# Two-layer 3x3 convolution on one core: statistics sums moved from VectorE to ScalarE's accumulator, and an opening chain with fewer steps

## The diff under test

- `by_act(b, n)` names the chunks (n = 1, 2, 4, 5, ... 28 of image 0, 19 in number; n = 1 and 2 of every other image) whose statistics are no longer read by VectorE. There ScalarE writes the high part with a sum into `act_sum`, and a second pass over the same PSUM chunk squares it with another sum; its elements go, as bf16, where `lo1` afterwards writes the low part. `act_part` turns the two sums into one more count, mean and deviation entry for the aggregation.
- In image 0 `lo1` is issued one chunk later, before `lo0`. In other images `hi1` of such a chunk is issued before `hi0`, `lo1` before `lo0`, and `weights1` moves from n = 0 to n = 1.
- In the opening chain, steps on separate columns are merged by broadcast, constant factors are folded into tables, steps that depend on nothing recent no longer wait for the one before, and sines and cosines of the multiples come from ScalarE with scale and bias for each partition instead of recurrences on VectorE.
- The first image's weights are loaded by two queues, 8 loads on the SyncE one and 4 on the GpSimd one; the first four `pad` and `lo0` run ahead of `weights0`. ScalarE no longer waits for the last step of the chain ahead of its first `hi0`; that step is ahead of the `lo0` calls on VectorE.
- GpSimd's `row_ends` moves behind the Newton steps and `alpha`.

```diff
-PARTS = [(0, 10), (10, 20), (20, NFULL - 1)]
-PART_AT = CB * (NFULL - 1) * 6
-STATS = PART_AT + 3 * len(PARTS) + (CB + 1) * 6
+TAIL0 = NFULL - 3
+PARTS = [(0, 10), (10, 20), (20, TAIL0)]
+
+
+def by_act(b, n):
+
+    return n < TAIL0 and (n % 3 != 0 if b == 0 else 0 < n < 3)
+
+
+def dve_chunks(b, lo, hi):
+
+    return [n for n in range(lo, hi) if not by_act(b, n)]
+
+
+def act_chunks(b):
+
+    return [n for n in range(TAIL0) if by_act(b, n)]
+
+
+PART_AT = CB * 6 * max(len(dve_chunks(b, 0, TAIL0)) for b in range(2))
+TAIL_AT = PART_AT + 3 * (len(PARTS) + 1)
+STATS = TAIL_AT + CB * 6 * (NFULL - TAIL0) + 6
+NACT = max(len(act_chunks(b)) for b in range(2))
...
+                if by_act(b, n):
+
+                    k = act_chunks(b).index(n)
+                    nc.scalar.activation(x1[:, 0, at_:at_ + CH], psum_of(JOB0[g], CH), ACT.Identity,
+                                         scale=gnp[:, 5, b:b + 1], accum_out=act_sum[:, 0, k:k + 1])
+                    nc.scalar.activation(x1[:, 1, at_:at_ + CH].bitcast(BF16), psum_of(JOB0[g], CH), ACT.Square,
+                                         scale=gnp[:, 5, b:b + 1], accum_out=act_sum[:, 1, k:k + 1]
+                                         ).then_inc(hi1_ready, 1)
+                    return
...
-            act.wait_ge(zve, Z_COSARG)
-            nc.scalar.activation(zc[:, 248:256], zc[:, 240:248], ACT.Sin).then_inc(zac, 1)
-            act.wait_ge(zve, Z_PHASE)
-            nc.scalar.activation(zc[:, 272:288], zc[:, 256:272], ACT.Sin).then_inc(zac, 1)
+            nc.scalar.activation(zc[:, 232:240], zc[:, 224:232], ACT.Tanh, bias=zc[:, 188:189]).then_inc(zac, 1)
+            act.wait_ge(zac, 3)
+            nc.scalar.activation(zc[:, 248:256], zc[:, 232:240], ACT.Sin, bias=c("quarter"), scale=math.pi / 4
+                                 ).then_inc(zac, 1)
+            act.wait_ge(zac, 4)
+            trig = c("trig", 2 * K3)
+            for k in range(2):
+                nc.scalar.activation(zc[0:2 * K3, 256 + 8 * k:264 + 8 * k], zc[0:2 * K3, 248:256], ACT.Sin,
+                                     bias=trig[:, 2 * k + 1:2 * k + 2], scale=trig[:, 2 * k:2 * k + 1]).then_inc(zac, 1)
...
-            act.wait_ge(zve, Z_S)
             for g in range(NX):
                 hi0(g)
             for g in range(ALL + LAG):
+                early = g < ALL and g >= NCH and by_act(*divmod(g, NCH))
+                if early:
+                    hi1(g)
                 if g + NX < ALL:
                     hi0(g + NX)
-                if g < ALL:
+                if g < ALL and not early:
                     hi1(g)
...
-            load_weights(0)
+            load_weights(sp, 0, ((1, 0), (1, 1)), w_in)
...
-            pool.wait_ge(zdma, 16)
+            pool.wait_ge(zdma, 16 * 4)
+            load_weights(pool, 0, ((0, 0), (0, 1)), w_soft)
...
-                row_ends(b)
                 pool.wait_ge(seeded, b + 1)
                 for turn in range(3):
                     link(G.tensor_scalar(stat["h"], stat["y"], stat["half"], stat["y"], ALU.mult, ALU.mult))
                     link(G.tensor_scalar(stat["y"], stat["h"], 1.5, stat["y"], ALU.add, ALU.mult))
                 G.tensor_scalar(stat["alpha"], stat["y"], X1S, gnp[:, 4, b:b + 1], ALU.mult, ALU.mult
                                 ).then_inc(alpha_ready, 1)
+                row_ends(b)
...
+            def go(ins):
+
+                count[0] += 1
+                ins.then_inc(zve, 1)
+                return count[0]
...
+            def newton(inv, std, var, tmp):
+
+                link(V.reciprocal(inv, std))
+                link(V.tensor_tensor(tmp, inv, inv, ALU.mult))
+                link(V.scalar_tensor_tensor(tmp, tmp, -0.5, var, ALU.mult, ALU.mult))
+                link(V.scalar_tensor_tensor(inv, tmp, 1.5, inv, ALU.add, ALU.mult))
...
+            at(link(V.tensor_tensor(wa, by_form(inv), rw[:, :].unsqueeze(1).to_broadcast([C, B, 3]), ALU.mult)), Z_WA)
...
+            after_act(3)
+            go(V.tensor_tensor(ztb, by_image(cf), by_tap(c("u", n2)), ALU.mult))
+            after_act()
+            link(V.tensor_tensor(zub, by_image(sf), by_tap(c("v", n2)), ALU.mult))
+            at(link(V.tensor_tensor(ztb, ztb, zub, ALU.add)), Z_T)
+            for g in range(NX):
+                pad(g)
...
+                b, n = divmod(g, NCH)
+                if by_act(b, n):
+                    ve.sem_inc(summed, 1)
+                    return
...
-                    ve.wait_ge(w_in, 16 * 12 * (b + 1))
+                    ve.wait_ge(w_in, 16 * (12 * b + 8))
+                    if b == 0:
+                        ve.wait_ge(w_soft, 16 * 4)
...
+            def act_part(b):
+
+                some = len(act_chunks(b))
+                count = float(CH * some)
+                triple = stats[:, PART_AT + 3 * len(PARTS):TAIL_AT]
+                bound = gnp[:, 4, b:b + 1]
+                if b < 2:
+                    V.memset(triple[:, 0:1], count)
+                k1 = post(V.tensor_reduce(stat["S"], act_sum[:, 0, 0:some], AX.X, ALU.add))
+                k2 = post(V.tensor_reduce(stat["SS"], act_sum[:, 1, 0:some], AX.X, ALU.add))
+                after(k1)
+                k3 = post(V.tensor_scalar(triple[:, 1:2], stat["S"], bound, 1.0 / (HS * count), ALU.mult, ALU.mult))
+                after(k2)
+                post(V.tensor_scalar(stat["SS"], stat["SS"], bound, bound, ALU.mult, ALU.mult))
+                after(k3)
+                k4 = post(V.tensor_scalar(stat["S"], triple[:, 1:2], triple[:, 1:2], -count, ALU.mult, ALU.mult))
+                after(k4)
+                after(post(V.tensor_scalar(triple[:, 2:3], stat["SS"], 1.0 / (HS * HS), stat["S"], ALU.mult, ALU.add)))
...
-            for k, (lo, hi) in enumerate(PARTS):
-                post(V.memset(stats[:, PART_AT + 3 * k:PART_AT + 3 * k + 1], float(CH * (hi - lo))))
-            after(steps[0])
             for g in range(NX):
-                pad(g)
+                lo0(g)
             for part in range(4):
                 weights0(0, part)
-            for g in range(NX):
-                lo0(g)
             pad(NX)
...
+                elif b == 0:
+
+                    if n > 0:
+                        lo1(g - 1)
+                    lo0(g + NX)
+                    if n == NFULL - 1:
+                        lo1(g)
+                elif by_act(b, n):
+                    if n == 1:
+                        weights1(b - 1)
+                    lo1(g)
+                    if g + NX < ALL:
+                        lo0(g + NX)
                 else:
                     if g + NX < ALL:
                         lo0(g + NX)
                     lo1(g)
-                    if n == 0 and b > 0:
-                        weights1(b - 1)
                 for k, (_, hi) in enumerate(PARTS):
                     if n == hi:
-                        after(part_sums(k))
+                        part_sums(b, k)
+                if n == (TAIL0 + 1 if b == 0 else 5):
+                    act_part(b)
...
-Z_MOM = Z_SUMS + 4 + 2
-Z_VAR = Z_MOM + 5
-Z_WA = Z_VAR + 5 + 4 + 3
-Z_FORMS = Z_WA + 1 + 6 + 1
-Z_BNVAR = Z_FORMS + 2 + 2 + 3 + 2 + 3 + 2 + 2
-Z_ANGLE = Z_BNVAR + 5 + 1 + 3 + 1
-Z_COSARG = Z_ANGLE + 1
-Z_PHASE = Z_COSARG + 2
-Z_T = Z_PHASE + 10 + 6 + 3
+Z_MOM = Z_SUMS + 5
+Z_VAR = Z_MOM + 4
+Z_WA = Z_VAR + 4 + 1
+Z_FORMS = Z_WA + 3 + 4 + 1
+Z_BNVAR = Z_FORMS + 3 + 10
+Z_ANGLE = Z_BNVAR + 4 + 3
+Z_T = Z_ANGLE + 3
```

More of the change, by code:

```diff
@@ L1 @@
+import math
 from contextlib import ExitStack
@@ L63 @@
 _FIRST = [("mask_g", 128), ("fold", 16), ("rep", 128), ("pair", 16), ("id16", 16),
-          ("ones", 128), ("u", 9), ("v", 9), ("cm", 4), ("sm", 3), ("image", 8)]
+          ("ones", 128), ("u", 9), ("v", 9), ("trig", 4), ("quarter", 1), ("image", 8)]
 def places(table):
@@ L119, in conv_program @@
         gnp = sb("gnp", [P, 6, B])
+        act_sum = sb("act_sum", [P, 2, NACT])
         sm = sb("sm", [P, 40])
@@ L177, in conv_program @@
         w_in = sem("w_in")
+        w_soft = sem("w_soft")
         pad_done = sem("pad_done")
@@ L217, in taps_out, with load_weights @@
                               ).then_inc(signal, 16)
+        def load_weights(eng, b, groups, signal):
+            for half, r in groups:
+                for ci in range(2):
+                    g = ((half * 2 + r) * 2 + ci) * C
+                    for rows, m in (((r, 4), 0),) if half == 0 else (((2 + r, 2), 0), ((r, 2), 128)):
+                        eng.dma_start(w32[g:g + C, m:m + 64 * rows[1]].rearrange("c (a m) -> c a m", m=64),
+                                      taps[b, :, rows[0]:rows[0] + rows[1], ci:ci + 4, :].rearrange(
+                                          "c a q o -> c a (q o)")).then_inc(signal, 16)
         def reads(n):
@@ L632, in at @@
[L632 to L706, removed]
@@ L707, in _ @@
-            link(V.tensor_reduce(zm, ob(qs), AX.X, ALU.add))
-            link(V.tensor_scalar(zm, zm, 1.0 / B, None, ALU.mult))
-            for k in range(3):
```

(161 more changed lines are left out.)

70 lines of the change are left out of this document (12 added, 58 removed).

## The computation

```python
# x: (8, 16, 512, 512) float32
def _gn(v, G=8, eps=1e-5):
    g = v.reshape(B_, G, C_ // G, H_, W_)
    m = jnp.mean(g, axis=(2, 3, 4), keepdims=True)
    s = jnp.var(g, axis=(2, 3, 4), keepdims=True)
    return ((g - m) / jnp.sqrt(s + eps)).reshape(v.shape)

# layer 0: input = _gn(x)
z = jnp.einsum('bchw,oc->bohw', x, rot_w) + rot_b[None, :, None, None]
mu = jnp.mean(z, axis=(0, 2, 3), keepdims=True)
var = jnp.mean((z - mu) ** 2, axis=(0, 2, 3), keepdims=True)
z = (z - mu) * lax.rsqrt(var + BN_EPS)
z = z * bn_gamma[None, :, None, None] + bn_beta[None, :, None, None]
angle = jnp.sum(jnp.mean(z, axis=(2, 3)), axis=1, keepdims=True)
angle = jnp.tanh(angle) * (jnp.pi / 4)
cos_theta = jnp.cos(angle)[:, 0]
phase = jnp.exp(-2j * jnp.pi * (cos_theta[:, None, None, None] * fsum))
w_rot = (w_fft_real + 1j * w_fft_imag)[None] * phase[:, None, None]
rotated = jnp.fft.ifftn(w_rot, axes=(-3, -2, -1)).real
w2d = rotated[:, :, :, K // 2, :, :]        # a 16x16x3x3 filter for each image
# 3x3 convolution of each image with its own filter, zero padding 1

# layer 1: input = _gn(x); a circular 3x3 convolution, written with fft2, of 16 to 16 channels

x = x + layer0(_gn(x))
x = x + layer1(_gn(x))
```

## Where the time went without the edit

| | before |
|---|---|
| median of 3 runs | 1844.71 us |
| profiled execution, its time | 1844.59 us |
| its span | 1842.8 us |
| TensorE busy | 1667.6 us (90%) |
| VectorE busy | 1430.5 us (78%) |
| ScalarE busy | 1136.3 us (62%) |
| GpSimd busy | 123.6 us (7%) |
| mean granted TensorE clock | 0.968 |

### One profiled run, no edit

How to read it: one execution, slowest core, us unless ns; L and a number is a source line. 1 busy time by engine, 2 the same in 40 slices (tenths; PEclk the granted TensorE clock), 3 DMA queues, 4 the chain that set the end, 5 groups by cost and what they waited for, 6 DMA issues and landing times.

```text
span 1842.8 us, 65260 instructions
## 1 busy us (share of the span) xinstructions
PE 1667.6 (90%) x29275; PEld 1428.3 (78%) x29275; DVE 1430.5 (78%) x2222; ACT 1136.3 (62%) x944; POOL 123.6 (7%) x357
## 2 busy tenths in 40 slices
PE   6878888367669999999999999999999999999899
PEld 5777888233346667998899799979997999799755
DVE  6989999579987878888788878787878887787500
ACT  6887888235546665666566566656665666566444
POOL 0000000110020002001000200020002000100100
PEclk9999999789989999999999999999999999999999
DMA  9999999144446655666566656556665666566245
GB/s 386 421 421 422 421 422 422 69 126 132 120 121 205 202 198 183 210 204 197 187 203 200 202 182 213 198 181 211 204 199 184 205 206 200 182 204 199 105 181 203
DMA packets 101974, 411.57 MB, mean 223 GB/s; under 512 B 17139, under 2 KB 19688, under 8 KB 85352
## 3 DMA queue, kind: packets, MB, share of 16 engines
q1 hardware_dynamic: 101064, 407.88, 63.0%
q0 software_dynamic: 672, 0.08, 0.1%
HBM read 271.82 MB, written 136.07 MB: 221 GB/s over the span
## 4 chain that ended last, share of the span: by engine, by line
PE 65%; DVE 19%; DMA 6%; issue 5%; POOL 3%; ACT 1%; SPq 1%; DVEq 0%; POOLq 0%; ACTq 0%
PE ps L385 33%; PE ps L378 30%; DVE x L599 6%; DMA x<-x_pix 5%; DVE stats L866 3%; DVE nat L818 3%; DVE x L831 3%; POOL x L526 1%; ACT x L454 1%; POOL sm L571 1%; PE ps L329 0%; POOL sm L570 0%; POOL x L529 0%; PE ps L330 0%; DVE stats L899 0%
## 5 line engine op out<-in xcount | busy, mean ns | idle before, releaser
L378 PE MATMUL ps<-nat,wc 64*64 64x512 f16 (+1 forms) x12480 | 1271.9, 382 | 73.2 <-DVE nat L818 40.8
L385 PE MATMUL ps<-x,wc 64*64 64x512 f16 (+1 forms) x12585 | 1253.2, 376 | 12.8 <-POOL x L579 12.2
L378 PEld LDWEIGHTS ps<-nat,wc 64*64 64x64 f16 x12480 | 726.7, 108 | 196.2 <-issue 49.2
L385 PEld LDWEIGHTS ps<-x,wc 64*64 64x64 f16 x12585 | 734.3, 107 | 105.2 <-POOL x L579 15.7
L476 ACT ACTIVATE nat<-xin,gnp 128x1024 f16<-128x1024 f32 (+1 forms) x264 | 299.8, 1137 | 352.5 <-PE ps L378 336.7
L486 ACT ACTIVATE x<-ps,gnp 128x1024 f16<-128x1024 f32 (+1 forms) x264 | 289.7, 1097 | 184.2 <-DVE stats L866 184.1
L831 DVE SCALAR_TENSOR_TENSOR x<-ps,gnp,x 128x1024 f16<-128x1024 f32 (+1 forms) x264 | 333.1, 1262 | 6.1 <-ACT x L486 5.9
L497 ACT ACTIVATE outb<-ps,bias 128x1024 f32<-128x1024 f32 (+1 forms) x264 | 289.6, 1097 | 77.4 <-PE ps L385 62.5
L866 DVE BATCH_NORM_STATS2 stats<-ps 128x6 f32<-128x512 f32 (+1 forms) x520 | 335.7, 686 | 0.1
L818 DVE SCALAR_TENSOR_TENSOR nat<-xin,gnp,nat 128x1024 f16<-128x1024 f32 (+1 forms) x264 | 331.3, 1256 | 0.3 <-ACT nat L476 0.3
L329 PE MATMUL ps<-x 128*128 128x129 f16 x2048 | 259.0, 227 | 58.5 <-DVE x L599 58.3
(11 more groups left out here) (134 smaller groups left out, 212.1 us busy)
## 6 DMA issues: line engine op xcount, KB each, us to landing
x<-x_pix SPq DMA_DIRECT2D x128, 1024.0 KB, 13.6
xin<-x_tiles SPq DMA_DIRECT2D x256, 512.0 KB, 3.8
out<-outb SPq DMA_DIRECT2D x256, 512.0 KB, 4.1
xin<-x_tiles SPq DMA_DIRECT2D x8, 192.5 KB, 2.4
out<-outb SPq DMA_DIRECT2D x8, 192.5 KB, 2.9
w<-taps_scratch SPq DMA_DIRECT2D x64, 8.0 KB, 1.9
w<-taps_scratch SPq DMA_DIRECT2D x32, 16.0 KB, 2.6
taps_scratch<-x POOLq DMA_DIRECT2D x21, 3.0 KB, 2.0
```

What stands on the lines that cost most here:

```text
L378: return nc.tensor.matmul(ps[64 * kind:64 * kind + 64, bank, 0:w], lhs, nat[rows, xhl, a:a + w], start=first, stop=last)
L385: ins = nc.tensor.matmul(ps[64 * kind:64 * kind + 64, bank, done:done + part], lhs, x1[rows, xhl, z:z + part], start=first and done == 0, ...
```

## Measured

Faster: a run takes 2.4% less time than it did.

| | before | after |
|---|---|---|
| median | 1845.33 us (4 runs, 1844.09 to 1846.11) | 1799.56 us (4 runs, 1798.45 to 1801.28) |
| profiled execution, its time | 1844.59 us | 1799.18 us |
| its span | 1842.8 us | 1797.4 us |
| TensorE busy | 1667.6 us (90%) | 1655.8 us (92%) |
| VectorE busy | 1430.5 us (78%) | 1388.3 us (77%) |

The ratio is 0.9756, 95% interval 0.9744 to 0.9769: faster, by 45.8 us.

What follows compares the result with a forecast made beforehand. VectorE was taken to pace image 0, a mostly VectorE serial chain the opening, and full TensorE the other images. 1844.7 - 12 (opening) - 23 (image 0) + 1 (last image) = 1811 us, range 1803 to 1823.

Steps and rivals of the forecast that it cites:

- the mixed stretch: Later stretch of the kernel where TensorE was busy 182.05 of 185 us; taken as full, so savings on VectorE there count 0.
- Opening: Serial chain and weight loads up to the first layer-0 matmul at 375.90 us; 8 us plus 4 us, together 12 us less.
- The taps: End of the opening chain, at 361.20 us before; fewer and less dependent steps, two or three ScalarE steps added: 8 us off.
- the loads and first passes behind them: Between taps and first matmul: eight loads instead of twelve on one queue, pads and lo0 passes run meanwhile; 4 us less.
- The numbered steps up to the taps: Steps of the opening chain, mostly VectorE at some 0.2 us each; the change was to cut them from 82 to 46.
- Image 0: Layer-0 chunks paced by VectorE; 19 chunks without two statistics reads, 19 x 1.38 = 26 us less, net 23 us.
- The sum of the accumulators: New work in image 0 for combining ScalarE's sums; it was to cost about 1.7 us.
- ScalarE did not become the pace: Image 0: ScalarE some 3.4 us on light chunks, VectorE slower over three; otherwise 5.9 us and 1863 us total; slower: 0.02.
- Images 1 to 7: The other images: TensorE is full, so taking two chunks' statistics off VectorE is worth 0.
- End of the last image: Edge rows move behind the seed at the last image; at most 1 us lost.

## Looking back

### Why the prediction was wrong: the direction and two of its terms held, the mixed stretch was taken for full

The change made the kernel 45.8 us faster (1845.33 to 1799.56 us), and the largest part of that is image 0, which VectorE paces: with the statistics of 17 of its 19 chunks put back on VectorE the kernel took 1814.6 us, 15.0 us more. The rest is the shorter opening chain (with it alone the kernel took 1829.6 us, 15.1 us less than before, 12.8 of them up to the first mask) and the later images. The prediction was 1811 us, 11 us too slow: the 13.7 us that it left out in the later images, and some of it hidden by image 0, which brought 3.7 us less than forecast.

- **Opening, forecast 12 us.** It held, a little small. The taps came 9.5 us earlier (forecast 8), and the loads and first passes behind them took 4.8 us less (forecast 4), so the first layer-0 matmul came 14.3 us earlier. The first result was masked 13.1 us earlier, as TensorE did its first 84 matmuls at a mean granted clock of 0.55 where it had been 0.62 (9.86 and 8.64 us). The numbered steps up to the taps went from 82 to 48, not to 46; what each kind of saved step was worth is not shown. With the new opening alone image 0 still took 133.3 us, so none of it was lost behind VectorE; 2.6 of that kernel's 15.1 us came from images 1 to 7.
- **Image 0, forecast 23 us net; measured 19.3.** The mechanism was right and the size off. The sum itself was uneven: 26 us less 1.7 is 24, and 23 was taken. Two statistics reads of 689 ns were counted in full, 1.38 us a chunk, but with 17 chunks put back each brought only 0.97 us: 16.5 us and not 23.5. Of the 7.0 us between them, the trace accounts for about 4.5. Profile times of consecutive VectorE instructions overlap: statistics that read 1.29 us are followed 1.21 us later by the next pass (2.9 us for 17 chunks). And VectorE waits for TensorE before some masks (0.21 us at 449.65 us), in image 0 for 3.9 us together, where it was 2.3 with the 17 chunks put back. The rest stays open. The sum of the accumulators took 1.0 us, forecast 1.7. ScalarE did not become the pace, as forecast, though a light chunk took it 3.7 us and not 3.4: the two reads of the accumulator cost 0.2 us each. It was busy 93.1 us of image 0's 113.9, VectorE 107.5.
- **Images 1 to 7, forecast 0; measured -13.7 us.** This is the step that failed: TensorE was called full because it was busy 182.05 of 185 us. It was full in the middle of an image (120.00 us of 120, before and after) but fed late at each start. Before, each of six image starts had TensorE idle for 1.9 to 2.1 us until VectorE's low pass of chunk 1 freed a PSUM slot, and then about 3.4 us at the lower of its two clock levels. From image to image it went from 174.2 to 171.4 us (1044.9 to 1028.4 us for six), and the first such interval, behind image 0, grew by 2.8 us.
- Of the 16.5 us of the six intervals, 7.4 are idle time of TensorE (17.1 us before, 9.7 after). That is the lighter starts, and they need both of their parts: with the summed chunks moved to mid-image the idle time was 16.5 us (the kernel took 1806.0 us), with `weights1` put back behind chunk 0 it was 16.0 us (1806.8 us), with everything at the starts as before 16.8 us. With the aggregation of the last part put back behind chunk 31 the six intervals took 2.2 us more, 1.6 of it idle.
- The other 9.1 us are busy time of TensorE for the same work, and the falls of the clock account for about 8. With the opening alone changed, three of the six intervals had a fall and TensorE was busy 171.3 us in them, 169.9 in the others; that is 1.4 us a fall, 8.4 for six (an estimate from these two). That the new starts keep the clock up is not shown: with all starts as before, but image 0 new and ScalarE summing two chunks in mid-image, no start had a fall either. So the larger part of this gain came with changes whose link to it is unknown.
- **End of the last image, forecast at most 1 us lost; measured 0.8.** It held, but the same move costs at the end of image 0 too: with the edge rows ahead of the Newton steps, as before the change, the kernel took 1795.7 us, 3.8 less than the changed one, and the wait there was 6.1 us and not 7.8. The 95% intervals of the two ratios touch (0.9722 to 0.9754, 0.9744 to 0.9769), but the profile puts 2.5 us of it behind image 0 and 1.7 at the end. This is why the starts as a whole are worth only about 1 us (with all of them as before it took 1800.9 us): the earlier alpha takes back most of what the lighter chunks give. The prediction had this cost at the last image alone.

The Trainium skill, "Perfetto Trace Analysis", Optimization Strategy, says that the same gap repeating for a stretch on the engine that should be saturated can mean too little SBUF or PSUM for the next tile. The trace before agrees in kind, with a gap that comes back once an image: 1.9 us idle, ended 0.1 us after the pass that frees the slot. The Trainium skill, "TensorE: Matmul & The Clock Gate", A second HAM failure mode: psum-queue depth-cycling, tells of a kernel that cycled through PSUM and whose clock fell and rose again because of short idle times between groups of matmuls. Here the trace agrees for the kernel before (a fall behind each of the six stalls, with clock readings of 0.52 and 0.63 behind the first), but a stall of 1.87 us left it at 1.00 in the kernel with the old starts; what decides it stays open, and so does why the six falls of before had gone in that kernel. These counts are of one profiled execution of each kernel.

### What to carry to other kernels

A busy share of 98% is no proof that an engine is full: look for a wait that returns once a stage, add what the clock does behind it, and multiply by the stages. Where an engine that is not the bottleneck holds up the full one at a stage boundary, take work off that boundary: here two chunks lighter there cut TensorE's idle time by 7 us, and the same two in mid-image left it as it was. One part of such a change can be worth nothing without the other. When a step is moved to let another start earlier, check what now waits for the step itself; here the later images took the same time with the early alpha and without it (1028.42 and 1028.45 us), and the edge rows that waited for it cost 3.8 us.

### What the runs showed of the hardware that was not expected

- ScalarE's sum is nearly free: a pass over 128x1024 took 1104 ns with it and 1112 without, and each accumulator read 191 to 198 ns.
- Behind equal stalls of about 2 us, TensorE's granted clock fell to the lower level in some image starts and not in others of one execution (0.94 and 1.00 over 30 us, 485 and 500 matmuls). In the five kernels whose chunks 1 and 2 were light it fell at none of 30 starts; in the four others at 11 of 24, behind idle times of 1.9 us as well as behind two short ones of 0.7 and 0.9 to 1.2 us. Idle times of 2.1 us were also followed by no fall.
- TensorE's wait for a VectorE pass is shown as "issue" when several semaphores are waited for; the times of the two instructions, 708.72 and 708.82 us, name the releaser.
